# Selection matrices of the attention stage: three operands in place of two

## The edit

Each matrix was a comparison of a row of column numbers with one value of each partition. Now the result of the comparison is also multiplied with a tile of ones of the same shape. The values that come out are the same, and so are the place in the program and the semaphore.

```diff
                         for s in range(c0 + 4 * k, c0 + 4 * k + 4):
-                            e.tensor_scalar(out=sel(s), in0=iota[:, :], scalar1=DL[:, s:s + 1], scalar2=None,
-                                            op0=ALU.is_equal).then_inc(sel_made, 1)
+                            e.scalar_tensor_tensor(out=sel(s), in0=iota[:, :], scalar=DL[:, s:s + 1], in1=ones[:, :],
+                                                   op0=ALU.is_equal, op1=ALU.mult).then_inc(sel_made, 1)
```

## What the kernel has to compute

```python
def _gat(x, src, dst, W, a_src, a_dst, b):
    n = x.shape[0]
    xw = (x @ W).reshape(n, H, FH)
    al_s = jnp.einsum('nhf,hf->nh', xw, a_src)
    al_d = jnp.einsum('nhf,hf->nh', xw, a_dst)
    e = jax.nn.leaky_relu(al_s[src] + al_d[dst], NEG_SLOPE)
    m = jax.ops.segment_max(e, dst, num_segments=n)
    ee = jnp.exp(e - m[dst])
    den = jax.ops.segment_sum(ee, dst, num_segments=n)
    alpha = ee / den[dst]
    out = jax.ops.segment_sum(alpha[:, :, None] * xw[src], dst, num_segments=n)
    return out.reshape(n, H * FH) + b
```

## Baseline

| | |
|---|---|
| median of 3 runs | 4445.09 us (4439.59 to 4449.3) |
| the profiled execution | 4443.71 us, its span 4441.9 us |
| PE busy | 3086.8 us, 69% of the span |
| VectorE (DVE) busy | 2556.4 us, 58% |
| GpSimd (POOL) busy | 3043.7 us, 69% |
| ScalarE (ACT) busy | 1117.5 us, 25% |
| attention's gathers, L2122 | x1564, mean 969 ns, 1515.8 us busy, 549.4 us idle before them |
| selection matrices of attention, L1048 | x1664, mean 298 ns, 368.6 us busy |
| first and last selection matrix start at | 2277.4 and 4360.2 us |

### Profiler output for the unedited kernel

One profiled execution on the slowest core, in us unless ns is written; L12 is line 12 of the kernel. 1 busy time (PEld: TensorE's weight loads), 2 busy tenths in 40 slices (PEclk: granted clock), 3 DMA queues, 4 the chain that ended last, 5 costly groups with the idle time before them and its releaser, 6 DMA issues.

```text
span 4441.9 us, 68766 instructions
## 1 busy us (share of the span) xinstructions
PE 3086.8 (69%) x13411; PEld 2249.7 (51%) x13411; DVE 2556.4 (58%) x9945; ACT 1117.5 (25%) x2623; POOL 3043.7 (69%) x3175
## 2 busy tenths in 40 slices
PE   7966777777766666666646667777773666777776
PEld 3434444444434444444425556566663555666665
DVE  6544444444434455555545667677774657777787
ACT  3311222222210111111122323333323223333333
POOL 1057777777757777777767777777735777777771
PEclk9966888888865555555555556656666556666666
DMA  7633444444432222222234444444424444444443
GB/s 249 255 112 99 147 147 155 149 148 156 157 116 58 65 65 66 65 66 66 66 80 108 109 109 109 110 112 112 113 54 104 109 110 110 110 112 113 113 114 86
DMA packets 404173, 500.20 MB, mean 113 GB/s; under 512 B 82550, under 2 KB 329652, under 8 KB 386612
## 3 DMA queue, kind: packets, MB, share of 16 engines
q0 software_dynamic: 100544, 208.67, 20.1%
q1 hardware_dynamic: 265684, 184.68, 13.3%
q10 hardware_dynamic: 37536, 102.42, 6.1%
HBM read 223.09 MB, written 160.17 MB: 86 GB/s over the span
## 4 chain that ended last, share of the span: by engine, by line
POOL 28%; PE 25%; issue 21%; DMA 18%; DVE 5%; ACT 2%; DVEq 1%; SPq 1%; ACTq 0%; POOLq 0%
POOL Gr L2122 21%; DMA Gr<-Ttab,GID 15%; PE B L1856 9%; POOL Gr L2100 7%; PE B L1754 6%; PE B L1817 4%; PE B L1998 2%; DMA Gr<-Gtab,SRC 2%; DVE XA L1149 1%; DVE Sr L1048 1%; PE B L608 1%; DMA Gr<-Gr 1%; PE B L1732 1%; PE B L609 1%; DVE XA L955 0%
## 5 line engine op out<-in xcount | busy, mean ns | idle before, releaser
L2100 POOL DMA_INDIRECT Gr<-Ttab,GID x1564 | 1496.7, 957 | 599.5 <-PE B L1856 267.3
L2122 POOL DMA_INDIRECT Gr<-Gtab,SRC x1564 | 1515.8, 969 | 549.4 <-issue 463.8
L1856 PE MATMUL B<-Gr,Sr 128*128 x3328 | 1001.0, 411 | 609.9 <-SPq L2141 499.9
L1856 PEld LDWEIGHTS B<-Gr,Sr 128*128 128x128 f32 x3328 | 732.4, 270 | 1070.1 <-issue 1056.2
L1998 PE MATMUL B<-Gr,Sr 128*128 128x136 f32 x3328 | 944.5, 425 | 152.6 <-DVE XA L1149 94.8
L1998 PEld LDWEIGHTS B<-Gr,Sr 128*128 128x128 f32 x3328 | 724.4, 288 | 223.6 <-DVE XA L1149 143.9
L955 DVE TENSOR_TENSOR XA<-XA,B 128x128 f32 x1664 | 474.7, 285 | 565.1 <-PE B L1856 514.9
L1149 DVE TENSOR_TENSOR XA<-XA,B 128x136 f32 x1664 | 483.0, 290 | 301.4 <-PE B L1998 256.0
L944 DVE TENSOR_SCALAR Sr<-iota,DL 128x128 f32<-128x128 f32 x1664 | 496.2, 303 | 21.5 <-issue 16.3
L1754 PE MATMUL B<-XA,H 128*128 128x512 f32 x664 | 414.3, 712 | 2.6 <-DVE H L618 0.7
L1544 ACT CAST hold<-Sr 128x512 bf16<-128x512 f32 x416 | 257.3, 619 | 442.3 <-DVE Sr L1048 429.2
(11 more groups left out here) (286 smaller groups left out, 2825.0 us busy)
## 6 DMA issues: line engine op xcount, KB each, us to landing
Gr<-Gr SPq DMA_DIRECT2D x1660, 66.0 KB
Ttab<-Sr ACTq DMA_DIRECT2D x83, 1024.0 KB, 4.2
Ttab<-Sr SPq DMA_DIRECT2D x51, 1024.0 KB, 3.9
Gr<-Ttab,GID POOLq DMA_INDIRECT x1564, 2.5
Gr<-Gtab,SRC POOLq DMA_INDIRECT x1564
Gtab<-Gr ACTq DMA_DIRECT2D x83, 66.0 KB
X1D<-Gr ACTq DMA_DIRECT2D x83, 64.0 KB
out<-Sr SPq DMA_DIRECT2D x12, 256.0 KB
```

The lines of the kernel that those rows point to most:

```text
L1856: e.matmul(B[banks[s % len(banks)]][:, 0:P], selr(s), Gr[:, bass.ds(o, P)], start=True, stop=True).then_inc(slot_mm, 1)
L2100: e.indirect_dma_start(out=Gr[:, (sn + 1) % TG * P:((sn + 1) % TG + 1) * P], out_offset=None, in_=Tt[L][:, :], in_offset=bass.IndirectOffs ...
L2122: e.indirect_dma_start(out=TILES[:, (t + 1) % TG * TW:((t + 1) % TG + 1) * TW], out_offset=None, in_=T2[L][0:NPAD][:, :], in_offset=bass.I ...
```

## Measured

New time over old: 1.0049, so close to no change.

The kernel with the change takes 4466.78 us, the median of 8 runs (4462.52 to 4472.27), against 4445.08 us (4439.59 to 4449.3, also 8 runs). The medians differ by 21.7 us, a ratio of 1.0049 with a 95% interval of 1.0038 to 1.006: half a per cent slower. The profiled execution has a span of 4458.7 us, 16.8 us above that of before.

A forecast was written before the change was run, and what follows sets the result against it. GpSimd's gathers were taken to set the pace in attention, with VectorE's extra work nearly all hidden under them. Only the part behind the gathers counted: 4445 + 8 = 4453 us, range 4432 to 4480 us.

The forecast's parts named there:

- slower as the likeliest side: Whole kernel: slower by over 0.2% had chance 0.46, within 0.2% 0.37, faster by over 0.2% 0.17.
- The price of the instruction: Attention layers: each of 1,664 VectorE matrix instructions takes 50 to 80 ns more, 85 to 130 us of VectorE work.
- The ends: Near each attention layer's end, as gathers run out: 50 to 80 matrices per layer cost time, 8 us in all.
- the extra work under the gathers fits into idle time: Attention: VectorE's busy share rises from 0.75 to about 0.81, and nearly all extra work hides under the gathers.
- The rival: Two-operand form conflicts with gathers over SBUF, three-operand doesn't: 15 ns less per gather, about 4430 us; faster side 0.17.
- The doubt added to it: Against the SBUF conflict being removed: the three-operand form's second input also lies in SBUF; no size given.

## Afterwards

### Why the prediction held in its range and left out a cost

The forecast was 4453 us, in a range of 4432 to 4480 us, with slower as the likeliest side. Measured were 4466.78 us: the direction and the range held, and the cost was 21.7 us where 8 us were forecast.

**The main cause, outright.** The three-operand instruction costs the kernel in two places. Gathers of GpSimd that run beside a burst of matrices get longer, and the mean of all goes from 969 to 975 ns; over 1,564 gathers, which set the pace of the attention layers, that is 9.0 us of gather time, and 9.3 us between first and last gathers. And the two ends, each from the last gather of a layer to the next layer's first or to the end of the span, grew from 184.1 to 193.6 us, by 9.5 us: a matrix comes every 0.262 us where it came every 0.196 us, and more is left to do after the last gather (68 additions instead of 64 in the second layer). The two parts make 18.8 us of the profiled executions, and the part of the span ahead of the changed code gives 2.1 us back. That is 16.8 us between the two spans; the 5 us more between the medians of the timed runs stand in no trace.

**The price of the instruction was right.** 50 to 80 ns more per matrix and 85 to 130 us of VectorE work were forecast, from the three-operand instructions that were already there (345 and 352 ns). Measured were 61 ns of busy time and 101.6 us for the matrices, 108.3 us for the engine.

**The ends came out near their size, in part by luck.** They were put at 8 us, as 2 x 65 matrices x 0.065 us, and the traces show 9.5 us. With the three-operand form in the last four of 26 chunks alone, the kernel took 4450.85 us against 4443.65, and its ends were 191.4 us against 184.1: so the form in the last chunks does cost about 7 us there. But only 24 to 32 matrices come after a layer's last gather, which at 0.066 us makes about 4 us for both layers. What is left behind the gathers counts too. Over all profiled kernels the end of the second layer grows with the number of additions left: 61 left with 85.0 us, 64 with 90.3, 66 with 94.3 to 95.8, 68 with 97.2, 72 with 98.2, 73 with 102.9 us. In the first layer 64 were left before and after, and the end still grew by 2.6 us.

**The step that failed was that the extra work under the gathers fits into idle time and so costs nothing.** It does fit: in the steady stretch VectorE went from 150 to 157 us in 200. But the step took the gather's length as given. GpSimd's idle time before the gathers hardly moved, 549.4 to 551.9 us; the gather instruction itself became longer. Half of the cost in the traces is this term, which the sum left out.

**The rival had the right place and the wrong sign.** It named a conflict between VectorE and the gathers over SBUF, and would have it that the three-operand form removes it, 15 ns per gather and a kernel at 4430 us. The doubt added to it, that the second input lies in SBUF too, was the better argument. The traces show the conflict gather by gather. Beside a matrix means here that one was being made in the first 0.94 us of the gather:

| how the matrices are made | gathers beside a matrix, mean | other gathers, mean |
|---|---|---|
| two operands, bursts of four (before) | 406, 994.1 ns | 1,158, 960.5 ns |
| three operands, bursts of four (after) | 495, 1005.7 ns | 1,069, 960.7 ns |
| two operands, a memset ahead of each | 460, 958.5 ns | 1,104, 960.6 ns |
| two operands, two memsets ahead of each | 468, 959.7 ns | 1,096, 962.8 ns |
| three operands, a memset ahead of each | 516, 974.5 ns | 1,048, 961.9 ns |
| four matrices by one instruction of two inputs | 360, 1099.3 ns | 1,204, 957.4 ns |

The other gathers stay where they were, so the lengthening belongs to the matrices. Over the 960.6 ns of the others it comes to 13.6 us before and 22.3 us after. The difference is the 9 us of the main cause. Had a gather beside a matrix cost no more than before, the 89 more that meet one would have added 3 us, an estimate; the rest is that each such gather pays more. The kernel with the four-matrix instruction was 69.2 us less busy on VectorE than before and yet took 4468.22 us against 4443.65, so VectorE's busy time as a whole isn't the cause.

The break between the instructions counts. With a memset that reads nothing ahead of each two-operand matrix, the lengthening is gone and the kernel took 4433.39 us. The relational layers make 1,664 matrices with the same two-operand instruction, each behind an instruction of another kind, and there the gathers beside a matrix take 956.7 ns and the others 957.5. So one such instruction doesn't lengthen a gather and a burst of four does. That the three-operand form pays more because of its second input is the likeliest reading, and not shown apart: its instructions also last 66 ns longer.

The Trainium skill (SBUF — State Buffer, section "🔬 SBUF: two separate sides") says that VectorE and GpSimd share one pair of SBUF ports, that an operation of VectorE which reads one tensor through both ports takes it, and one with two inputs in SBUF too, the latter only against a GpSimd operation that reads SBUF, and that whoever starts first holds the pair for the whole instruction while the other "fully blocks". For gathers that hold VectorE back the trace agrees: before, 128 of the 1,664 two-operand matrices took 400 to 532 ns, and each ended 34 to 115 ns after the end of the gather it had begun beside. After, the three-operand ones were never held so, 389 ns at the longest. The other way round a gather's wait is small on the mean, 34 ns beside the bursts of before and 45 ns beside those of after.

**What stays open.** By what mechanism a memset between the instructions spares the gathers, and why a second one gives the gain back in the ends (4454.03 us against 4449.26 with the two-operand form alone, gathers at 962 ns). A kernel in which VectorE's time alone grew by as much as with the change wasn't had, for the memsets overlapped their neighbours. The ends are not a measure of VectorE's time alone: with one memset the gather part fell by 12.7 us and the ends grew by 7.3 us, although matrices came only 10 ns further apart. TensorE's granted clock over the second layer's end was 0.68 after against 0.71 before, and 0.72 against 0.79 over the first's; what part of the 9.5 us belongs to it was not isolated.

### What to carry to other kernels

Where GpSimd's gathers set the pace, price a VectorE instruction twice: by its own time, which counts only where no gathers are left to hide it, and by what it does to a gather beside it, which can get longer even while VectorE has idle time. Bursts of instructions without a break were what did it here; the same instruction standing alone did not. Compare the mean of the gather, not only the idle time of the engines, before and after; a few nanoseconds on each of 1,564 instructions made half of this result. One merged instruction for four matrices saved VectorE 69 us of busy time, and the kernel lost 25 us.

### What the hardware showed that was not expected

- A VectorE memset of one column between two selection instructions made the kernel 0.24% faster (4433.39 against 4443.65 us): gathers 969 to 960 ns. With the three-operand form it took them from 975 to 966 ns.
- A gather can hold VectorE: before, 128 of 1,664 two-operand matrices were stretched to 400 to 532 ns and ended just behind a gather (34 to 115 ns). With the three-operand form none was, and yet it is the one that lengthens the gathers more.
- The memset shows a length of 59 ns, but one of them moves the matrices of a burst apart by only 10 ns (0.196 to 0.206 us) and two by 19 ns (0.215 us): nearly all of its length overlaps its neighbours.
- The gather's median length stayed between 951 and 955 ns in all eight kernels, while its mean went from 960 to 990 ns. It is a minority that gets longer: 159 of 1,564 took over 1.1 us in the kernel with the four-matrix instruction, against 55 before and 36 with one memset.
